# A relaid graph stage: chunks on partitions, values first, 128-row scores; TensorE does attention, values, scores in each batch

## What was changed

Differences are laid out so that the four point chunks sit on partition blocks of 32 and each of four heads has its own columns. The neighbour half of the projection is applied to the differences themselves (`values`), in FP16 with the weight as two parts and one common scale, before the weighting and not after it. A block-diagonal copy of the differences (`apart`) is written by four DMAs a batch, so that one score matmul uses 128 rows and makes four chunks' scores. The weights stay FP32 and are multiplied with the FP32 values into one PSUM bank, bank 6, which holds the layer's output. The last batch's softmax covers only its real groups. In the program, TensorE's batch is attention of two batches before, then values, then scores; VectorE takes outputs two batches late, not three. Gather, centre term and last projection are relaid to fit. The core of the diff:

```diff
-            ("x16", [P, 2, U_MAX, 4, HD], F16),
-            ("xT", [P, 3, U_MAX, P], F16),
+            ("x16", [P, 2, HEADS, U_MAX, HD], F16), ("apart", [P, 2, NCH, HEADS * U_MAX * HD], F16),
+            ("values", [P, 2, U_MAX * NCH * 64], F32),
-            ("pair", [P, 2, SLOTS, KNN, 2], F16), ("full", [P, 2, SC, 2], F16), ("fullT", [P, 2, SC], F32),
-            ("att", [P, 2, 4, U_MAX, HD, 2], F32),
+            ("full", [P, 2, SC], F32), ("fullT", [P, 2, SC], F32),
-        w.wnei = [st.enter_context(nc.sbuf_tensor(f"a_wnei{l}", [P, OUTS[l]], F32)) for l in range(2)]
+        w.wnei = [st.enter_context(nc.sbuf_tensor(f"a_wnei{l}", [P, 2, HEADS, NCH * OUTS[l]], F16)) for l in range(2)]
...
+    def pieces(q):
+
+
+        step = 512 // (NCH * OUTS[layer(q // NB)])
         nu = BATCH_U[q % NB]
-        return range(quarter * h, min(quarter * (h + 1), nu))
+        return [range(u, min(u + step, nu)) for u in range(0, nu, step)]
+
+    before = [0]
+    for q in range(NQ):
+        before.append(before[-1] + len(pieces(q)))
+
...
+            def set_apart(q):
+
+                sp.wait_ge(s.x16, q + 1)
+                if q >= 2:
+                    sp.wait_ge(s.scored, q - 1)
+                for c in range(NCH):
+                    rows = slice(HD * c, HD * (c + 1))
+                    sp.dma_start(w.apart[rows, q % 2, c, :], flat(w.x16[rows, q % 2])).then_inc(apart(q), 16)
+
...
                 if q >= 2:
+                    pool.wait_ge(s.valued, before[q - 1])
                     pool.wait_ge(s.scored, q - 1)
-                for c in range(4):
...
-            def low_half(q):
-                if not 0 <= q < NQ:
-                    return
-                pool.wait_ge(s.high, q + 1)
-                pool.tensor_tensor(w.pair[:, q % 2, :, :, 1], w.e[:, q % 2], w.pair[:, q % 2, :, :, 0],
-                                   ALU.subtract).then_inc(s.low, 1)
 
...
+            def keep_values(q, n):
+
+                if not 0 <= q < NQ or n >= len(pieces(q)):
                     return
-                i, us = halves.index((q, h)), cols(q, h)
-                act.wait_ge(s.part, i + 1)
-                for bank in range(2):
-                    ins = act.copy(
-                        custom(w.att[:, q % 2], 2 * (2 * bank * U_MAX + us[0]) * HD,
-                               [[2 * U_MAX * HD, 2], [1, 2 * len(us) * HD]]),
-                        custom(g.ps[:, 4 + bank, :], 0, [[2 * quarter * HD, 2], [1, 2 * len(us) * HD]]))
-                ins.then_inc(s.kept, 1)
+                us, cols = pieces(q)[n], NCH * OUTS[layer(q // NB)]
+                i = before[q] + n
+                act.wait_ge(s.valued, i + 1)
+                if q >= 2:
+                    act.wait_ge(s.mixed, q - 1)
+                act.copy(w.values[:, q % 2, us[0] * cols:(us[-1] + 1) * cols],
+                         g.ps[:, 4 + i % 2, 0:len(us) * cols]).then_inc(s.vkept, 1)
 
             def put_in_place(q):
                 if not 0 <= q < NQ:
                     return
-                act.wait_ge(s.low, q + 1)
+                act.wait_ge(s.normed, q + 1)
                 if q >= 2:
                     act.wait_ge(s.attn, q - 1)
                 for a in range(3):
-                    ins = act.mul(custom(w.full[:, q % 2], 2 * KNN * a, [[2 * HD, SLOTS], [1, 2 * KNN]]),
-                                  custom(w.pair[:, q % 2], 0, [[2 * KNN, SLOTS], [1, 2 * KNN]]), g.own[:, a:a + 1])
+                    ins = act.mul(custom(w.full[:, q % 2], KNN * a, [[HD, slots(q)], [1, KNN]]),
+                                  w.e[:, q % 2, 0:slots(q), :], g.own[:, a:a + 1])
                 ins.then_inc(s.placed, 1)
 
...
-                high_half(step - 1)
-                keep_mixed(step - 2, 0)
-                if step < NQ:
-                    n = BATCH_U[k] * P
-                    act.wait_ge(s.turned, step + 1)
-                    if step >= 3:
-                        act.wait_ge(s.part, upto[step - 2])
-                    act.copy(flat(w.xT[:, step % 3])[:, 0:n], g.ps[:, 6, :].bitcast(F16)[:, 0:n]).then_inc(s.xT, 1)
                 put_in_place(step - 1)
-                if not last:
-                    keep_mixed(step - 2, 1)
+                for n in range(2):
+                    keep_values(step, n)
                 if step < NQ:
                     act.wait_ge(s.shifted, step + 1)
-                    act.activation(flat(w.e[:, step % 2]), flat(w.e[:, step % 2]), ACT.Exp,
-                                   scale=INV_SQRT_HD).then_inc(s.exped, 1)
-                    if not layer(r):
-
-                        if k == 0:
-                            keys_there(act, s, group(r))
-                        for i in chunks(k):
-                            compare_high(act, w, s, i, group(r))
-                if k == 4 and r < runs:
-                    spread(r + 1)
+                    e = w.e[:, step % 2, 0:slots(step), :]
+                    act.activation(flat(e), flat(e), ACT.Exp, scale=INV_SQRT_HD).then_inc(s.exped, 1)
+                for n in range(2, 4):
+                    keep_values(step, n)
+                if step < NQ and not layer(r):
+
+                    if k == 0:
+                        keys_there(act, s, group(r))
+                    for i in chunks(k):
+                        compare_high(act, w, s, i, group(r))
                 if last:
                     keep_gathered(r + 1)
-                    keep_mixed(step - 2, 1)
...
-            def turn(q):
-                k = q % NB
-                pe.wait_ge(s.x16, q + 1)
-                if q:
-                    pe.wait_ge(s.xT, q)
-                if k == 0 and made(q // NB):
+            def scores(q):
+                if q % NB == 0 and made(q // NB):
                     pe.wait_ge(s.sorted, made(q // NB))
-                for u in range(BATCH_U[k]):
-                    ins = pe.transpose(g.ps[:, 6, :].bitcast(F16)[:, P * u:P * (u + 1)], flat(w.x16[:, q % 2, u]),
-                                       g.ident16[:, :])
-                ins.then_inc(s.turned, 1)
-
-            def scores(q):
                 if q >= 2:
                     pe.wait_ge(s.packed, q - 1)
+                pe.wait_ge(apart(q), 16 * NCH * (q // 2 + 1))
                 base = 2 * (q % 2)
-                for i in range(2):
-                    pe.matmul(g.ps[:, base + i, :], g.identb[:, :], flat(g.mask), start=True, stop=False,
-                              skip_group_check=True)
                 nu = BATCH_U[q % NB]
-                for h in range(HEADS):
-                    if h >= 2:
-                        fence(h - 2)
-                    for u in range(nu):
-                        at = (h // 2 * U_MAX + u) * HD
-                        for c in range(4):
-                            v = w.x16[HD * h:HD * (h + 1), q % 2, u, c, :]
-                            ins = pe.matmul(g.ps[HD * c:HD * (c + 1), base + h % 2, at:at + HD], v, v,
-                                            start=False, stop=(u == nu - 1), skip_group_check=True)
-                    if h < 2:
-                        fenced(ins)
+                for bank in range(2 if nu > U_MAX // 2 else 1):
+                    ins = pe.matmul(g.ps[:, base + bank, :], g.identb[:, :], flat(g.mask), start=True, stop=False,
+                                    skip_group_check=True)
+                for u in range(nu):
+                    bank, at = base + u // 4, u % 4 * P
+                    for h in range(HEADS):
+                        ins = pe.matmul(g.ps[HD * h:HD * (h + 1), bank, at:at + P], w.x16[:, q % 2, h, u, :],
+                                        custom(w.apart[:, q % 2], (h * U_MAX + u) * HD,
+                                               [[HEADS * U_MAX * HD, NCH], [1, HD]]),
+                                        start=False, stop=(u % 4 == 3 or u == nu - 1), skip_group_check=True)
                 ins.then_inc(s.scored, 1)
 
-            def attention(q, h):
-                if not 0 <= q < NQ or (q, h) not in halves:
-                    return
-                i = halves.index((q, h))
-                weights = w.fullT[:, q % 2, :].bitcast(F16)
-                pe.wait_ge(s.attn, q + 1)
-                pe.wait_ge(s.xT, q + 1)
-                if i:
-                    pe.wait_ge(s.kept, i)
-                for c in range(4):
-                    rows = slice(HD * c, HD * (c + 1))
-                    if c >= 2:
-                        fence(c - 2)
-                    for u in cols(q, h):
-                        for a in range(HEADS):
-                            group = ((a % 2) * 2 + a // 2) * U_MAX + u
-                            at = 2 * (c // 2 * quarter + u % quarter) * HD
-                            ins = pe.matmul(g.ps[HD * a:HD * (a + 1), 4 + c % 2, at:at + 2 * HD],
-                                            w.xT[rows, q % 3, u, HD * a:HD * (a + 1)],
-                                            weights[rows, 2 * HD * group:2 * HD * (group + 1)],
```

(155 more changed lines are left out.)

201 lines of the change are left out of this document (115 added, 86 removed).

## The program it belongs to

```python
def _get_graph_features(feats, inds_list, perm, W_lin, b_lin, k=10):
    # four space-filling-curve orders; 10 neighbours of each of 512 points
    ...
    x16 = x.astype(jnp.float16).astype(jnp.float32)      # centre, neighbour - centre
    qh = x16.reshape(B * N, k, nheads, headdim)           # headdim 32
    scores = jnp.einsum('bihd,bjhd->bhij', qh, qh) / np.float32(np.sqrt(headdim))
    attn = jax.nn.softmax(scores, axis=-1)
    out = jnp.einsum('bhij,bjhd->bihd', attn, qh).reshape(B * N, k, total)
    fused = out @ W_lin.T + b_lin
    return fused.reshape(B, N, k, 64)
...
h1 = jnp.einsum('oc,bnkc->bonk', W_conv1, g1)
h1 = _lrelu(_instance_norm(h1, (2, 3)))
feats1 = h1.max(axis=-1)
```

## The kernel as it stood

| | before |
|---|---|
| time, median of three runs | 4370.47 us (4367.32 to 4372.9) |
| profiled execution, time / span | 4372.17 / 4370.4 us |
| TensorE busy | 3270.2 us, 75% |
| VectorE busy | 2792.8 us, 64% |
| ScalarE busy | 2324.9 us, 53% |
| GpSimd busy | 1099.6 us, 25% |
| mean granted TensorE clock, whole span | 0.756 |
| granted clock, 800 to 1200 us | 0.65 |

### Its profile

How to read it: one execution, slowest core, us unless ns; L and a number is a source line. 1 busy time by engine, 2 the same in 40 slices (tenths; PEclk the granted TensorE clock), 3 DMA queues, 4 the chain that set the end, 5 groups by cost and what they waited for, 6 DMA issues and landing times. The chain is left out here.

```text
span 4370.4 us, 132890 instructions
## 1 busy us (share of the span) xinstructions
PE 3270.2 (75%) x58640; PEld 1915.1 (44%) x58640; DVE 2792.8 (64%) x5345; ACT 2324.9 (53%) x3825; POOL 1099.6 (25%) x1561
## 2 busy tenths in 40 slices
PE   0177776776767777677775698998998998998855
PEld 0144443444444444444443333554554554554343
DVE  6578876788767887678776383654555555553052
ACT  0375664757647676475663123665665665663020
POOL 0233332333323232233330221222222322321000
PEclk6556666566665766667666899999999999998856
DMA  0200001000010000100000211000000000001100
GB/s 18 85 23 4 24 3 43 23 3 24 4 43 22 10 17 3 43 23 21 6 4 13 83 48 40 22 12 12 22 12 12 22 12 12 22 12 40 49 0 25
DMA packets 27689, 99.88 MB, mean 23 GB/s; under 512 B 7979, under 2 KB 9520, under 8 KB 18775
## 3 DMA queue, kind: packets, MB, share of 16 engines
q1 hardware_dynamic: 27094, 91.12, 5.9%
HBM read 86.55 MB, written 4.55 MB: 21 GB/s over the span
## 5 line engine op out<-in xcount | busy, mean ns | idle before, releaser
L1787 DVE RECIPROCAL at_R<-at_R 128x512 f32<-128x512 f32 x128 | 429.2, 3353 | 319.6 <-ACT at_R L1741 319.6
L578 POOL TENSOR_TENSOR a_x<-a_sorted,a_centre 128x240 f16<-128x240 f32 (+1 forms) x768 | 444.1, 608 | 386.7 <-ACT a_sorted L633 306.7
L809 PE MATMUL ps<-a_fullT,a_xT 32*32 32x64 f16 x22016 | 343.8, 223 | 243.5 <-DVE a_fullT L940 142.4
L643 ACT COPY a_att<-ps 128x512 f32<-128x512 f32 (+1 forms) x704 | 369.9, 578 | 253.0 <-PE ps L809 250.6
L828 PE MATMUL ps<-a_att,a_wnei 128*64 128x256 f32 (+3 forms) x3072 | 416.9, 522 | 67.3 <-ACT a_att L643 27.3
L1626 POOL TENSOR_SCALAR at_pr<-at_pr,at_sum 128x544 f32<-128x544 f32 x128 | 210.4, 1644 | 921.5 <-DVE at_sum L1809 921.5
L656 ACT ACTIVATE a_full<-a_pair,g_own 128x640 f16<-128x640 f16 x576 | 438.3, 837 | 2.6 <-POOL a_pair L601 2.6
L809 PEld LDWEIGHTS ps<-a_fullT,a_xT 32*32 32x32 f16 x22016 | 235.3, 107 | 443.6 <-issue 194.8
L919 DVE TENSOR_REDUCE a_e<-ps 128x320 f32<-128x960 f32 x192 | 221.3, 1153 | 286.4 <-PE ps L786 286.2
L601 POOL TENSOR_TENSOR a_pair<-a_e,a_pair 128x320 f16<-128x320 f32 x192 | 172.5, 898 | 862.7 <-ACT a_pair L664 862.7
L786 PEld LDWEIGHTS ps<-a_x 32*32 32x32 f16 x22016 | 203.0, 95 | 188.0 <-issue 181.9
(11 more groups left out here) (421 smaller groups left out, 7046.5 us busy)
## 6 DMA issues: line engine op xcount, KB each, us to landing
a_row_hi<-scratch_keys_hi SPq DMA_DIRECT2D x18, 1024.0 KB, 4.7
a_row_lo<-scratch_keys_lo SPq DMA_DIRECT2D x18, 1024.0 KB, 6.8
g_xn<-in_ctxT SPq DMA_DIRECT2D x17, 1024.0 KB, 4.9
pl_wq<-in_wq SPq DMA_DIRECT2D x8, 1024.0 KB, 6.5
po_wo<-in_wo SPq DMA_DIRECT2D x8, 1024.0 KB, 4.8
e_wb<-in_e_wb SPq DMA_DIRECT2D x2, 1024.0 KB
ca_wk<-in_wk SPq DMA_DIRECT2D x1, 2048.0 KB, 15.2
ca_wv<-in_wv SPq DMA_DIRECT2D x1, 2048.0 KB, 19.4
```

The lines of the kernel that those rows point to most:

```text
L578: ins = pool.tensor_tensor(custom(w.x16[:, q % 2], HD * c, [[4 * HD, nu], [KNN, 3], [1, KNN]]), custom(w.sorted[:, r % 2], P * c + at, [[3 ...
L643: ins = act.copy(custom(w.att[:, q % 2], 2 * (2 * bank * U_MAX + us[0]) * HD, [[2 * U_MAX * HD, 2], [1, 2 * len(us) * HD]]), custom(g.ps[: ...
L809: ins = pe.matmul(g.ps[HD * a:HD * (a + 1), 4 + c % 2, at:at + 2 * HD], w.xT[rows, q % 3, u, HD * a:HD * (a + 1)], weights[rows, 2 * HD * ...
L1787: link(dve.reciprocal(t.R[:, j % 2, :], t.R[:, j % 2, :]))
```

## A guess before measuring

VectorE bounded layer-0 batches before; after, its score-to-take work and TensorE's work were to add up instead of overlapping. Some 12 us more on each of 32 runs, 390 us, gave 4,760 us, range 4,420 to 5,000.

## Measured

The kernel now needs 9.1% more time.

The changed kernel takes 4769.38 us (median of four runs, 4764.13 to 4773.84). The kernel before took 4371.68 us beside it. The ratio is 1.0905 with a 95% interval of 1.089 to 1.092: 398 us slower. The forecast was 4,760 us. The profiled execution has a span of 4772.0 us.

The account below looks back on a forecast made before the run.

Parts of the forecast that it names:

- the ring: Graph stage: attention's one output bank waits for VectorE's take behind the newest scores; some 5.3 us adds to TensorE's work.
- The rival that the relaid work itself is the cost: Follow-up forecasts: TensorE's FP32 attention loads and four-way values set the pace; reordered kernels stay within 100 us of 4,769.
- VectorE's part of the ring: Layer-0 batch, score start to output take on VectorE: 4.95 us, some 5.3 with two handoffs.
- TensorE's part in layer 0: Layer-0 batch: mask 1.06 us, values about 1.8, scores 0.9, attention's FP32 loads probably 2; sum 5.8 us.
- The growth of a layer-0 batch: Graph stage, layer 0: a full batch takes 11 us instead of 7.7.
- In layer 1: Graph stage, layer-1 batch: 256-column values and two attention column groups make 8 us plus 5.7, nearly 14 instead of some 10.
- The ends of a run: Each run: the short sixth batch saves some 4 us; the copy before its first scores costs 2 us.
- The average of 12 us a run: Graph stage: about 14 us on four full batches, less some 4, plus 2; over 32 runs 390 us.
- The strongest other side: Graph stage: high TensorE clock, hidden loads, 9 us ring in both layers, 3 us a run back: 4,280 us; faster 0.13.

## Review

### Why the prediction was right, and which terms were mis-sized

The forecast was 4,760 us; the kernel takes 4769.4 us, against 4371.7 before. The prediction named the mechanism: TensorE's attention waits for its one output bank, VectorE empties that bank only behind its work on the newest scores, and so the work of the two adds up where it overlapped before. The runs bear this out. The closeness of the number is in part luck, as the terms below show.

**The main cause.** The change makes TensorE and VectorE work in turn. TensorE begins a batch with the attention, whose single output bank VectorE frees (the take, `keep_outputs`) only behind the shift, turn and normalisation of the newest scores; VectorE's next scores come only after attention and values. TensorE waits 761 us for that take. With VectorE's order alone altered, so that it turns and takes before it shifts, the wait is 148 us and the kernel takes 4493.4 us: 276 of the 398 us lost come back. With TensorE's order altered (scores, attention, values, and ScalarE's value copies moved behind the exponential, as that order needs) the wait is 333 us and the kernel takes 4549.5 us. With one more 0.49 us operation on VectorE ahead of the take it takes 4841.6 us, and with the same operation behind the take 4783.6 us. These four runs touch the ring from both sides and agree.

**The rival that the relaid work itself is the cost** falls as the main cause: these reorderings remove no work. What it can still account for is the rest, 121 us. With the ring broken on VectorE, layer 0 runs take 64.1 us against 63.7 before, so hardly anything is lost there and nothing gained; layer 1 runs take 69.2 against 63.3, 94 us over 16 runs, and start and end of the stage cost some 20 us. In layer 1 the trace of that kernel shows a second ring, through ScalarE's copies of the values, 10.6 us around. Moving the copies ahead of the spread of the weights did not shorten the kernel (4570.8 us), it moved the wait to VectorE, so how much of the 94 us that ring costs stays open.

**VectorE's part of the ring,** from the start of the scores' reduction to the end of the take, was put at 4.95 us and two handoffs, and held: 5.02 us in a layer-0 batch of the changed kernel, and TensorE idle for 5.22 us before the attention.

**TensorE's part in layer 0,** put at 5.8 us, was too large. From the start of the attention to the end of the scores the means behind the second, third and fourth scores of a run are 4.5 to 4.9 us (3.9 to 6.5 one by one). The excess was the FP32 attention: its 64 loads and passes in four column groups took 1.08 us, not 2, and the values began 0.85 us behind its start; values, mask and scores took 3.7 to 4.1 us, close to the 3.8 foreseen. The prediction also said that the change cuts 256 attention matmuls to about 130; the traces have 128 in a full batch before and 64 passes after. Its sum used 64, so the time does not hang on this.

**The growth of a layer-0 batch,** from 7.7 to 11 us, was foreseen three times too large: over the first five ways of a run the mean goes from 9.0 to 9.9 us. The 7.7 us was read from one batch, and the 11 has the attention too long.

**In layer 1** a batch was to take nearly 14 us in place of some 10. Over the same five ways the mean goes from 10.1 to 13.1 us, 15 us a run, and in the middle of a run from 8.1 and 8.3 to 12.8 and 13.5. So this part was right.

**The ends of a run** were to give back 4 us by the short sixth batch and to cost 2 us for the copy by DMA. The copy was sized well: TensorE waits 87.7 us for it, 2.7 us a run. The saving did not come. The way from the sixth batch to the next run grew, from 19.0 to 20.3 us in layer 0 and from 12.9 to 15.9 in layer 1. That copy stands there, and TensorE's wait for GpSimd's first differences of a run grew from 80 to 144 us in all.

**The average of 12 us a run** is therefore right by errors that cancel: the growth was 6.1 us in layer 0, where far more was foreseen, and 18.0 in layer 1, where the run's end added what was to be saved. The sum also left out the later start of the stage.

**The strongest other side,** 4,280 us with a ring of 9 us everywhere and quicker run ends, was wrong in layer 1, where a batch never came below 12 us in the middle of a run, and in the run ends, which became longer.

The Trainium skill, "Perfetto Trace Analysis", section "Optimization Strategy", says that a gap that repeats through a stretch can mean too few buffers in SBUF or PSUM. The gap here is of that kind, at one output bank; yet 276 us came back with the same one bank, by the order in which VectorE frees it. What a second output bank would give was not run.

### What to carry to other kernels

Before an order within a batch is chosen, follow the ring: from an engine's last product through the other engine's program, in its order, to what frees the first product's buffer. Durations on that ring add up however idle the engines look: the same 0.49 us operation cost 72 to 76 us in all on the ring and 14 to 26 us off it. When one ring is broken, other waits grow, here those for ScalarE's copies, so measure each order, and do not count the removed wait (613 us) as the gain (276 us).

### What the runs showed of the hardware that was not expected

TensorE was granted a higher clock in the changed kernel though it was busy for less of the time. Busy time by stretch in the changed kernel (us from and to, length, then busy time of PE, PEld, DVE, ACT and POOL, granted clock, DMA share, GB/s):

```profile
800.00:1200.00 400.00, 204.15 (x4827) 157.37 (x4855) 245.28 (x566) 130.73 (x263) 78.94 (x156) 0.71 0.14 43
```

The kernel before had 300.8 us of TensorE work and 0.65 in the same stretch; both are mixtures of 1.2 and 2.4 GHz.

One VectorE operation, the subtraction of the row maximum, took twice its time when it met GpSimd in the kernel whose VectorE turns and takes first. Timelines of VectorE and GpSimd of that kernel:

```profile
1010.37 2.31 POOL L649 TENSOR_TENSOR a_x<-a_sorted,a_centre 128x240 f16<-128x240 f32 x4 [8.30 <-PE ps L816]
1012.06 0.97 DVE L944 TENSOR_TENSOR a_e<-a_e,a_rmax 128x320 f32<-128x320 f32 x1
```

It ended 1012.06 + 0.97 - (1010.37 + 2.31) = 0.35 us after GpSimd did. Of the 192 such subtractions in that kernel, the 122 that met no GpSimd instruction took 0.49 us at most; 65 of the other 70 took more than 0.6 us, 60 of them more than 0.9, together 30 us more than at 0.49. Of these, 22 us lie in layer 1, on the way round the second ring, so part of what that reordering left unrecovered may lie here; no run separates it. In the changed kernel, in a batch where the two overlap as well, it is the other way round:

```profile
1026.84 2.58 POOL L649 TENSOR_TENSOR a_x<-a_sorted,a_centre 128x240 f16<-128x240 f32 x4 [6.96 <-PE ps L816]
1028.45 0.49 DVE L944 TENSOR_TENSOR a_e<-a_e,a_rmax 128x320 f32<-128x320 f32 x1
```

VectorE took 0.49 us, and GpSimd's four operations 2.58 us: three of 0.60 to 0.61 us and the last, which began behind VectorE's, of 0.89. The Trainium skill, "SBUF — State Buffer", section "SBUF: two separate sides", says that VectorE operations with two SBUF inputs and GpSimd exclude each other for a whole instruction; these rows agree with it.
